# A two-branch graph convolution and expert MLP on eight cores: the order of the loads, the division of the splits, and padded operands

## What was changed

1. The four small constants (cst, bcol, bbc, brow), issued in the midst of adj before, are issued behind adj, x and x2, each with a semaphore of its own; each user waits for what it needs.
2. ScalarE's own queue issues a load of 16 columns of all of adj's rows at the start (`touched`, which nothing reads) and x2's first group.
3. x is loaded, and its moments and shift computed, two groups ahead instead of one. x2's high parts of groups 1 and up move from VectorE to ScalarE, ahead of the next group's normalisation.
4. The 14-row operands of the tail (wT, sel, brow_ext, w_ext) get 128 rows or columns, the rest zero; brow_ext is formed by GpSimd between the halves' reciprocal deviations; first_hi and sel are formed in ScalarE's tail.
5. 18 idle matmuls warm up TensorE instead of 14, and 3 more stand behind each of the first chunk's two products of the x2 branch. The last chunks go chunk by chunk through both branches.

```diff
             load_x(0)
-            load_x2(0)
-            for g in range(XG):
+            load_chunk(0)
+            load_x(1)
+            load_chunk(1)
+            load_x2(1)
+            load_x(2)
+            for g in range(1, XG):
                 load_chunk(CPG * g)
...
+                load_chunk(CPG * g + 1)
                 if g + 1 < XG:
                     load_x2(g + 1)
-                if g == XG // 2 - 1:
-                    sp.dma_start(cst[:], consts).then_inc(const_landed, 16)
-                    sp.dma_start(bcol[:], bias_cols).then_inc(const_landed, 16)
-                    sp.dma_start(bbc[:], bias_bc.partition_broadcast(P)).then_inc(const_landed, 16)
-                    sp.dma_start(brow[:], bias_rows).then_inc(const_landed, 16)
+                if g + 2 < XG:
+                    load_x(g + 2)
+            sp.dma_start(bbc[:], bias_bc.partition_broadcast(P)).then_inc(bias_bc_landed, 16)
+            sp.dma_start(bcol[:], bias_cols).then_inc(bias_cols_landed, 16)
             sp.dma_start(w_plain[:], weights).then_inc(weights_landed, 16)
-            sp.dma_start(w_exp2[:], w_exp2_in).then_inc(weights_landed, 16)
             sp.dma_start(x_bias[:], own_x.rearrange("(p t) f -> p (t f)", t=T)).then_inc(own_x_landed, 16)
+            sp.dma_start(cst[:], consts).then_inc(consts_landed, 16)
+            sp.dma_start(w_exp2[:], w_exp2_in).then_inc(w_exp2_landed, 16)
+            sp.dma_start(brow[:], bias_rows).then_inc(brow_landed, 16)
...
+            act.dma_start(touched[:], adj[:, 0:TOUCH]).then_inc(touch_landed, 16)
+            act.dma_start(x2_slot(0), by_tile(x2_rows[0])).then_inc(x2_landed[0], 16)
...
+            split_x2(1)
+            normalise_x(1, range(T))
+            split_z(1, range(T))
             for g in range(1, XG):
                 split_chunk(CPG * g)
-                normalise_x(g, range(T))
-                split_z(g, range(T))
                 split_chunk(CPG * g + 1)
...
+                if g + 1 < XG:
+                    split_x2(g + 1)
+                    normalise_x(g + 1, range(T))
+                    split_z(g + 1, range(T))
...
+            x_moments(1)
             split_chunk(1)
-            x_moments(1)
-            split_x2(1)
+            x_shift(1)
+            x_moments(2)
+            x_shift(2)
             for g in range(1, XG):
-                x_shift(g)
                 split_chunk(CPG * g)
-                if g + 1 < XG:
-                    x_moments(g + 1)
                 split_z(g, range(T), z_hi_act, g + 1)
                 split_chunk(CPG * g + 1)
-                if g + 1 < XG:
-                    split_x2(g + 1)
-                if g == XG - 3:
-                    setup()
+                if g + 2 < XG:
+                    x_moments(g + 2)
+                if g + 2 < XG:
+                    x_shift(g + 2)
+            scales()
...
-                    dst = ps(ROWS_BANK, part)[0:WROWS, tile_cols(t - part.tiles[0])]
+                    dst = ps(ROWS_BANK, part)[:, tile_cols(t - part.tiles[0])]
```

More of the change, by code:

```diff
@@ L25 @@
 CUT = 2
-AHEAD = 2
-WARM_UP = 14
+TOUCH = 16
+WARM_UP = 18
+BRIDGE = 3
 LN_EPS = 1e-5
@@ L70 @@
 SCALAR_TAIL = (
-    (0, "input", 0), (1, "partial", 0), (0, "conv", 0), (0, "conv", 2), (0, "conv", 4), (1, "conv", 0),
-    (1, "conv", 2), (1, "conv", 4), (0, "features", 0), (0, "mlp", 0), (0, "mlp", 1), (0, "exp", 0),
+    (0, "input", 0), (1, "partial", 0), (0, "first", 0), (0, "conv", 0), (0, "conv", 2), (0, "conv", 4), (1, "conv", 0),
+    (1, "conv", 2), (1, "conv", 4), (0, "sel", 0), (0, "features", 0), (0, "mlp", 0), (0, "mlp", 1), (0, "exp", 0),
     (0, "mlp", 2), (0, "mlp", 3), (0, "mlp", 4), (0, "exp", 1), (1, "features", 0), (0, "mlp", 5),
@@ L88 @@
 GPSIMD_TAIL = (
-    (0, "rstd", 0), (1, "rstd", 0),
+    (0, "rstd", 0), (0, "brow", 0), (1, "rstd", 0), (0, "brow", 1),
 )
@@ L149, in gnn_moe_kernel @@
         y = sb("y", [P, ROWS])
-        wT = sb("wT", [WROWS, ROWS], F32R)
+        wT = sb("wT", [P, ROWS], F32R)
         cst = sb("cst", [P, C_COLS])
-        sel = sb("sel", [WROWS, 2 * P], F32R)
+        sel = sb("sel", [P, 2 * P], F32R)
         bcol = sb("bcol", [P, B_COLS])
@@ L157, in gnn_moe_kernel @@
         brow_lo = sb("brow_lo", [WROWS, P])
-        brow_ext = sb("brow_ext", [WROWS, P], F32R)
+        brow_part = sb("brow_part", [WROWS, P])
+        brow_ext = sb("brow_ext", [P, P], F32R)
         scale = sb("scale", [P, 2])
@@ L180, in gnn_moe_kernel @@
         gw_norm = sb("gw_norm", [P, T, NEXP])
-        w_ext = sb("w_ext", [P, T, WROWS], F32R)
+        w_ext = sb("w_ext", [P, T, P], F32R)
+        touched = sb("touched", [P, TOUCH])
         banks = ctx.enter_context(nc.psum_tensor("banks", [P, 8, ROWS], F32))
@@ L200, in gnn_moe_kernel @@
         x2_landed = [sem(f"x2_landed{g}") for g in range(XG)]
-        const_landed, weights_landed, own_x_landed = sem("const_landed"), sem("weights_landed"), sem("own_x_landed")
+        consts_landed, bias_cols_landed, bias_bc_landed, brow_landed = (
+            sem("consts_landed"), sem("bias_cols_landed"), sem("bias_bc_landed"), sem("brow_landed"))
+        weights_landed, w_exp2_landed, own_x_landed, touch_landed = (
+            sem("weights_landed"), sem("w_exp2_landed"), sem("own_x_landed"), sem("touch_landed"))
         gate_bias_landed, stored = sem("gate_bias_landed"), sem("stored")
@@ L209, in gnn_moe_kernel @@
             sem("ln_part"), sem("ln_stats"), sem("rstd_step"), sem("rstd_ready"))
-        setup_step, dve_setup, act_setup, pool_setup, eps_ready, warm_ready = (
-            sem("setup_step"), sem("dve_setup"), sem("act_setup"), sem("pool_setup"), sem("eps_ready"),
-            sem("warm_ready"))
+        scale_ready, sel_ready, first_lo_ready, eps_ready, warm_ready = (
+            sem("scale_ready"), sem("sel_ready"), sem("first_lo_ready"), sem("eps_ready"), sem("warm_ready"))
+        w_ext_ready, brow_step, brow_ready = sem("w_ext_ready"), sem("brow_step"), sem("brow_ready")
         idle_ready, shift_ready = sem("idle_ready"), sem("shift_ready")
@@ L301, in _ @@
             load_x(0)
-            load_x2(0)
-            for g in range(XG):
-                load_chunk(CPG * g)
-                if g == 0:
-                    load_chunk(1)
-                if g + 1 < XG:
-                    load_x(g + 1)
-                if g > 0:
-                    load_chunk(CPG * g + 1)
+            load_chunk(0)
[4 more added lines that the diff above has]
+            for g in range(1, XG):
+                load_chunk(CPG * g)
+                load_chunk(CPG * g + 1)
                 if g + 1 < XG:
                     load_x2(g + 1)
-                if g == XG // 2 - 1:
-                    sp.dma_start(cst[:], consts).then_inc(const_landed, 16)
-                    sp.dma_start(bcol[:], bias_cols).then_inc(const_landed, 16)
-                    sp.dma_start(bbc[:], bias_bc.partition_broadcast(P)).then_inc(const_landed, 16)
-                    sp.dma_start(brow[:], bias_rows).then_inc(const_landed, 16)
+                if g + 2 < XG:
+                    load_x(g + 2)
+            sp.dma_start(bbc[:], bias_bc.partition_broadcast(P)).then_inc(bias_bc_landed, 16)
+            sp.dma_start(bcol[:], bias_cols).then_inc(bias_cols_landed, 16)
             sp.dma_start(w_plain[:], weights).then_inc(weights_landed, 16)
-            sp.dma_start(w_exp2[:], w_exp2_in).then_inc(weights_landed, 16)
             sp.dma_start(x_bias[:], own_x.rearrange("(p t) f -> p (t f)", t=T)).then_inc(own_x_landed, 16)
+            sp.dma_start(cst[:], consts).then_inc(consts_landed, 16)
+            sp.dma_start(w_exp2[:], w_exp2_in).then_inc(w_exp2_landed, 16)
+            sp.dma_start(brow[:], bias_rows).then_inc(brow_landed, 16)
             gate_bias_row = bias_cols.rearrange("p b -> b p")[B_GATE, 0:NEXP]
@@ L333, in _ @@
             nc.gpsimd.memset(mhalf[:], -0.5).then_inc(eps_ready, 1)
+            nc.gpsimd.memset(w_ext[:, :, 0:3 * NEXP].bitcast(F32), 0.0).then_inc(w_ext_ready, 1)
+            nc.gpsimd.memset(w_ext[:, :, 3 * NEXP:WROWS].bitcast(F32), 1.0).then_inc(w_ext_ready, 1)
+            nc.gpsimd.memset(w_ext[:, :, WROWS:P].bitcast(F32), 0.0).then_inc(w_ext_ready, 1)
+            nc.gpsimd.memset(brow_ext[:].bitcast(F32), 0.0).then_inc(brow_step, 1)
             pool.wait_ge(eps_ready, 2)
@@ L355, in inverse_stds @@
                 inverse_std(g, slice(0, T), rstd_step, rstd_ready, g + 1)
[L357 to L360, removed]
-                if g + 1 < XG:
[L362 to L365, removed]
+            for g in range(XG + 1):
+                if g >= 2:
+                    split_x2(g - 1)
+                if g < XG:
+                    inverse_stds(g)
             pool.wait_ge(own_x_landed, 16)
-            pool.wait_ge(const_landed, 64)
+            pool.wait_ge(bias_bc_landed, 16)
             nc.gpsimd.tensor_tensor(by_tile(x_bias[:]), by_tile(x_bias[:]),
@@ L372, in _, with brow_rows @@
```

(100 more changed lines are left out.)

## The computation

```python
def conv(x, a, eps, W, b):                 # x: 4096x128, a: 4096x4096, fp32
    h = (2.0 + eps[0]) * (a @ x)
    for i in range(3):
        h = relu(h @ W[i].T + b[i])
    return h

o1 = conv(layernorm(x), adj, eps1, W1, b1)
o2 = conv(x2, adj, eps2, W2, b2)
x = x + concatenate((o1, o2), axis=1) @ Wm.T + bm
n = layernorm(x)
shared = relu(relu(n @ sW1 + sb1) @ sW2 + sb2) @ sW3 + sb3
experts = [relu(relu(n @ eW1[e] + eb1[e]) @ eW2[e] + eb2[e]) @ eW3[e] + eb3[e] for e in range(4)]
out = x + shared + sum(w[e] * experts[e])  # w: softmax over the best 2 of 4 softmaxed gates
```

## Where the time went without the edit

| what | value |
|---|---|
| profiled execution | 92.36 us, span 90.6 us on core 2, the slowest (88.4 to 90.6) |
| busy over the span | PE 74.5 us, DVE 59.4, ACT 48.4, POOL 31.0 |
| read from HBM by one core | 14.45 MB |
| DMA share of the engines in 40 slices of 2.27 us | 1979999999979999999999610000000000000011 |
| GB/s in slices 10 to 24 | 245 318 187 202 215 345 360 333 290 322 318 344 346 228 50 |
| granted clock, core 2, 4.5 to 17.8 us / after | 0.74 / 1.00 |

### Profiler output for the unedited kernel

The page is one execution under the profiler, slowest core; times in us unless marked ns, Lnnn a source line. Parts: engine busy times, 40 slices in busy tenths (PEclk is TensorE's granted clock), DMA queues, the critical chain, the costliest instruction groups (busy, mean ns, idle before and its releaser), DMA issues.

```text
span 90.5 us, 1182 instructions; the slowest of 8 cores (88.4 to 90.6 us)
## 1 busy us (share of the span) xinstructions
PE 74.5 (82%) x372; PEld 55.8 (62%) x372; DVE 59.4 (66%) x192; ACT 48.4 (53%) x93; POOL 31.0 (34%) x35
## 2 busy tenths in 40 slices
PE   4950779274999999959959939999999997999980
PEld 1310358043888888648648638899994693956760
DVE  1450994989989815979899994623556678473330
ACT  6023914496969409846934969505224358593200
POOL 1050006536969750393561267490003030000000
PEclk9999999999999999999999999999999999999997
DMA  1979999999979999999999610000000000000011
GB/s 33 244 124 296 287 331 334 289 357 245 318 187 202 215 345 360 333 290 322 318 344 346 228 50 0 0 7 0 0 0 0 0 0 0 4 0 7 0 58 58
DMA packets 6610, 14.78 MB, mean 163 GB/s; under 512 B 1342, under 2 KB 1996, under 8 KB 6476
## 3 DMA queue, kind: packets, MB, share of 16 engines
q1 hardware_dynamic: 6604, 14.71, 55.1%
HBM read 14.45 MB, written 0.26 MB: 162 GB/s over the span
## 4 chain that ended last, share of the span: by engine, by line
PE 36%; SPq 18%; DMA 18%; DVE 11%; ACT 5%; POOL 4%; issue 4%; POOLq 1%; ACTq 0%
DMA adj_raw<-in_adj_dram 18%; PE banks L765 6%; PE banks L771 5%; PE banks L768 5%; PE banks L913 4%; SPq L299 4%; DVE adj_lo L490 4%; PE banks L816 4%; SPq L288 4%; ACT adj_hi L391 4%; SPq L291 3%; POOL rstd L344 3%; PE banks L880 3%; SPq L317 2%; PE banks L830 2%
## 5 line engine op out<-in xcount | busy, mean ns | idle before, releaser
L765 PE MATMUL banks<-adj_hi,z_hi 128*128 128x512 f32 (+1 forms) x72 | 27.7, 385 | 10.8 <-DVE adj_lo L490 7.2
L771 PE MATMUL banks<-adj_lo,z_hi 128*128 128x512 f32 (+1 forms) x72 | 26.6, 370 | 0.5 <-DVE adj_lo L490 0.5
L768 PE MATMUL banks<-adj_hi,z_lo 128*128 128x512 f32 (+1 forms) x72 | 26.4, 367 | 0.0
L490 DVE TENSOR_TENSOR adj_lo<-adj_raw,adj_hi 128x1024 fp32r<-128x1024 f32 (+1 forms) x18 | 19.7, 1102 | 7.1 <-ACT adj_hi L391 7.0
L765 PEld LDWEIGHTS banks<-adj_hi,z_hi 128*128 128x128 f32 x72 | 13.5, 188 | 15.9 <-DVE adj_lo L490 9.3
L391 ACT ACTIVATE adj_hi<-adj_raw 128x1024 fp32r<-128x1024 f32 (+1 forms) x18 | 16.8, 954 | 8.7 <-DMA adj_raw<-in_adj_dram 8.7
L397 ACT ACTIVATE z_raw<-z_raw,shift,rstd 128x128 f32<-128x128 f32 x30 | 12.5, 486 | 9.2 <-DVE shift L527 9.2
L338 POOL TENSOR_TENSOR var<-mv,eps 128x4 f32<-128x4 f32 (+1 forms) x10 | 4.8, 479 | 36.8 <-DVE mv L502 36.8
L771 PEld LDWEIGHTS banks<-adj_lo,z_hi 128*128 128x128 f32 x72 | 13.5, 188 | 3.6 <-DVE adj_lo L490 1.3
L430 ACT ACTIVATE work<-banks,bcol 128x256 f32<-128x256 f32 x22 | 9.7, 476 | 9.8 <-PE banks L816 6.5
L768 PEld LDWEIGHTS banks<-adj_hi,z_lo 128*128 128x128 f32 x72 | 13.6, 188 | 2.1
(11 more groups left out here) (82 smaller groups left out, 74.4 us busy)
## 6 DMA issues: line engine op xcount, KB each, us to landing
adj_raw<-in_adj_dram SPq DMA_DIRECT2D x14, 512.0 KB, 16.1
z_raw<-in_x_dram SPq DMA_DIRECT2D x16, 256.0 KB, 14.1
w_plain<-in_weights_dram SPq DMA_DIRECT2D x1, 1152.0 KB, 15.6
adj_raw<-in_adj_dram SPq DMA_DIRECT2D x4, 256.0 KB, 6.8
x_bias<-in_own_x_dram SPq DMA_DIRECT2D x1, 256.0 KB, 17.5
out_dram<-y SPq DMA_DIRECT2D x2, 128.0 KB, 1.7
cst<-in_consts_dram SPq DMA_DIRECT2D x1, 201.0 KB
w_exp<-in_w_exp_dram SPq DMA_DIRECT2D x1, 128.0 KB, 17.5
```

What stands on the lines that cost most here:

```text
L490: nc.vector.tensor_tensor(adj_lo[:, c, cols], adj_raw[:, c, cols], adj_hi[:, c % SPLIT_RING, cols].bitcast(F32), ALU.subtract).then_inc(ad ...
L765: nc.tensor.matmul(dst, zh, ah, start=start, stop=False)
L768: nc.tensor.matmul(dst, zl, ah, start=False, stop=False)
L771: return nc.tensor.matmul(dst, zh, al, start=False, stop=stop)
```

## Timing with the edit

The edit cost 6.6% of the run time.

| | before | changed |
|---|---|---|
| median time | 93.05 us | 98.71 us |
| ratio to before | | 1.066, 95% interval 1.045 to 1.087 |
| profiled execution, its span | 92.36 us, 90.6 us | 98.89 us, 96.8 us (core 4) |
| PE / DVE / ACT / POOL busy | 74.5 / 59.4 / 48.4 / 31.0 us | 80.9 / 61.2 / 51.6 / 28.2 us |

The kernel is 6.6% slower, where 88.0 us was forecast. The spans of the eight cores lie between 94.1 and 96.8 us, against 88.4 to 90.6 us before, so every core lost. The ratio is taken from the fast runs alone, so it differs a little from the quotient of the two medians. Most of it is lost ahead of the tail: ScalarE's first step on the finished sums starts at 66.70 us, against 61.09 us before.

What follows compares the result with a forecast made beforehand. The prediction took TensorE to pace the aggregation, barely, at 5.5 us a group. From 93.5 us it took 4 us of waits and 2 us for start and clock, added 0.5 us in the tail: 88.0 us, range 85.3 to 91.0.

Steps and rivals of the forecast that it cites:

- constants in the midst of adj: Aggregation: small constants issued amid adj make the next chunk land 16.02 us later, ScalarE waits 3.79 us; the change removes this.
- running moments and shifts two groups ahead: Aggregation: removes ScalarE's 2.73 us wait for a shift that VectorE works out too late.
- 4 us were to come back: Aggregation: of TensorE's 5.2 us in four waits for adj's low parts, 4 us is regained.
- TensorE the pace: Aggregation, per group: TensorE needs 5.5 us, ScalarE about 5.0, loading 1.5 MB 5.0, so TensorE paces, barely.
- the start and the bridged clock: Aggregation's start and its half-clock stretch (12 to 17 us): 2 us is regained.
- the strongest way to the slower side: Aggregation: in-order waits stretch ScalarE's 5.0 us a group past 5.5, and w_plain lands late: 95 us; slower by over 2%: 0.03.
- Weights that land too late: Second half of the slower case: w_plain, now behind everything, lands after the aggregation.
- The tail: After the aggregation: 0.5 us paid again as first_hi stands between ScalarE's steps; the 29 us stays otherwise.

## Afterwards

### Why the prediction was wrong

The main cause: the new order of the steps in a group made VectorE the engine that paces the aggregation. With the order of before put back on VectorE and ScalarE and everything else of the change kept, the kernel took 89.46 us, 0.980 of the kernel before (interval 0.968 to 0.991); with it, 98.71 us, 1.066 of it (1.045 to 1.087).

How it did so, from the traces:

- VectorE computes a group's moments, GpSimd turns them into the reciprocal deviation, and VectorE makes the shift from it. The change put the shift directly behind the moments, so VectorE stands through the round trip, 1.40 us in each steady group. In the kernel before with just this one move made, the time was 1.032 of what it had been (1.026 to 1.037).
- GpSimd's low part of x2, 1.28 us, comes directly behind the deviation, at the moment VectorE wants to make its shift, which then takes 1.23 us in place of 0.15. Held back until the shift was done, GpSimd's step stretched VectorE's next step but one from 0.68 to 1.78 us instead, and the kernel stayed at 97.84 us. With that subtraction given to VectorE itself, whose next step then starts 0.60 us later, the kernel fell to 93.08 us, 1.022 of the kernel before (1.015 to 1.029). With the moments moved ahead as well, so that most of the round trip is covered, it was 90.05 us, 0.989 (0.980 to 0.998), with ScalarE's steps still in the changed order.
- Together: 4.97 us a group before, less 0.34 for x2's high part that went to ScalarE, less 0.35 for a gap that closed, plus 1.40 and plus 1.10, is 6.78 us; 6.76 are measured. TensorE needs 5.44 us for a group's 24 products. The start of the loop has both terms too, with two moments and two shifts one behind the other: VectorE's first low part of group 1 starts at 20.29 us in place of 16.95, on cores whose first product starts 2.3 us apart.

The prediction's steps one by one:

- It said that constants in the midst of adj delay a chunk, and that this wait goes. It did: ScalarE waited 10.1 us in five for adj before, and the changed kernel's waits have no such line; with the order put back there are 1.8 us in two. The 16.02 us from issue to landing were not the delay, though: a chunk takes that long in both kernels (median 16.1 and 16.2 us). What the constants took was the queue, 4.62 us of issuing (13.35 to 17.97 us) before the next chunk's turn. And a wait taken away is worth only what the next limit leaves, and the new one was stricter.
- It said that running moments and shifts two groups ahead takes away ScalarE's wait for a shift (2.73 us in one place). This step failed, and turned the sign. TensorE's waits for adj's low parts, of which 4 us were to come back, rose from 5.2 to 7.5 us, and ScalarE's waits for shifts from 8.3 to 14.1 us, because the shift was not moved away from what it waits for: distance between groups was read where distance between steps on one in-order engine decides. The 2.73 us had another cause, too: six small steps that VectorE takes once (46.49 to 48.78 us) stood ahead of that shift, where the groups at 22 and 27 us had waited 0.76 and 0.75 us.
- It set TensorE (5.5 us a group), ScalarE (5.0) and the loads (5.0) side by side and called TensorE the pace. This step failed with it: VectorE's 6.76 us a group is the pace. VectorE, the busiest of the elementwise engines at 59.4 us, was left out, and so was what GpSimd takes from it. The sum for VectorE could have been made from the timeline of before. TensorE's own figure was right: in the kernel before, 24 products take 5.44 us where nothing holds them up (22.45 to 27.89 us).
- It counted 2 us for the start and the bridged clock. The first product of the aggregation starts at 8.74 us in the changed kernel, mean of the eight cores, and at 7.75 us before: 1.0 us lost. In all six kernels with the new start the mean lies between 8.2 and 8.7 us, in both with the old start at 7.6 to 7.8. x2's first group, now on ScalarE's queue behind the touching load, makes ScalarE wait 5.0 us on the profiled core (2.4 before), and 2.9 to 5.3 us over the eight cores (1.9 to 2.9). Core 4 also shows a stretch at half clock, 1.2 GHz, behind gaps of 3.36 and 1.12 us: its granted clock is 0.72 from 18 to 30 us. The idle matmuls did not reach that far. It cost nothing in the end, as TensorE has caught up and waits for VectorE again at 42.97 us. What the touching load does for itself was not tried.
- It named as the strongest way to the slower side that ScalarE's in-order waits stretch a group past TensorE's time, and gave all slower cases 0.03. The stretch came, on VectorE. ScalarE's added work did not bring it: the two kernels at 89.46 and 90.05 us have it too. Weights that land too late, its other half, did not come: they are issued at 33.87 us and land 17.0 us later.
- The tail: 0.5 us more was forecast. From ScalarE's first step on the sums to the end it is 30.1 us, against 29.5 before, on the profiled cores, so this term fits.

Even with the order put back the change is worth about 2% (0.9 to 3.2), not the 5.5 us of the forecast. There ScalarE's first step on the sums starts at 58.16 us in place of 61.09; these 2.9 us are rough, as the kernel before had a median of 93.05 us beside the one profile and of 91.53 beside the other. The aggregation starts late, TensorE has two waits of 1.7 us at 18.6 and 22.0 us (3.4 us for adj's low parts, 5.2 before), and VectorE still sets the pace at 5.73 us a group. How the 2% divides between the constants, the padding and the rest was not taken apart.

### What to carry to other kernels

Before judging "further ahead" as a gain, write down each in-order engine's steps for one period, with the round trips between a step and the one that needs its answer from another engine: what stands between the two must be longer than the trip, and the trip itself can grow beside that work: with the shift one place later, GpSimd's part of it went from 1.01 to 2.07 us, and the kernel stayed at 1.062 of the kernel before. Sum the period for every engine, the one with slack today too, and count GpSimd's elementwise steps into VectorE's sum wherever they meet its two-input steps. And look at which of VectorE's steps GpSimd's work will fall on after a reorder; a subtraction that cost VectorE 0.60 us of its own time was cheaper here than GpSimd's help, which cost it 1.1 us.

### What the runs showed of the hardware

- A GpSimd `tensor_tensor` of 128x512 (1.28 us) that has just started holds up a two-input step of VectorE's for about 1.1 us: 0.15 to 1.24 us for a shift of four columns, 0.68 to 1.78 us for a 128x512 subtraction. The one-input moments are not held up (0.86 us with GpSimd at work beside them or not). The Trainium skill, GPSIMD Engine Reference, section Specifications, says that GpSimd's SBUF interfaces are shared with VectorE and that there is contention with VectorE instructions that have two SBUF inputs; the traces agree with that. One-input steps are not all free of it: a 128x2 `tensor_scalar` of VectorE's took 1.28 us beside a GpSimd `tensor_tensor` in the kernel with the moments moved ahead, and 0.16 us with GpSimd idle in the one with the order put back.
- It goes the other way as well, and who comes first wins. GpSimd's 128x4 reciprocal deviation took 2.07 us when it started 0.02 us behind VectorE's 1.23 us low part, and 1.01 us when VectorE was idle. GpSimd's 1.28 us step took 2.28 us when it started 0.1 us behind one.
